# A layer norm, 16-head causal attention and an 8-expert gated feed-forward on 8 cores: redesigned start, router, maxima, last group and instruction orders

## What was changed

- Start: the own tokens' statistics are refined and normalised ahead of the other tokens' statistics, which come in parts of three blocks. Tokens and expert weights lie in DRAM so that each load is one contiguous block. All loads stay on the sync engine's queue.
- Router: fewer steps (16 instead of 20 in VectorE's list); the scores are compared with the best one in place, and the parts of the weights are the upper halves of fp32 words.
- Maxima: the split uses reductions with one input, where it was tensor-tensor steps and copies. One transpose turns them, where it was four, and four DMAs place them.
- Last group: its maxima aren't placed by DMA but added by products with a matrix `adder`; its B units are cut by tiles of 128 tokens, so that one tile's end runs while the other's is scored.
- Spread: the query and key columns are permuted, and each DMA into `rows` reads partitions at a stride of four, where it read 16 neighbours.
- The constant rows set by ScalarE are set by GpSimd; `hid` shares the memory of `gate`; 40 warming products where it was 44; all four orders are new.

```diff
...
-WARMING, WARM_AT_END = 44, 0
+WARMING = 40
...
+LAST = GROUPS - 1
+WHOLE = (((0, 0),), ((1, 0),), ((7, 0), (2, 0)), ((6, 0), (3, 0)), ((5, 0), (4, 0)))
+BY_TILE = (((0, 1), (1, 1), (3, 1)), ((2, 1), (0, 2), (6, 2)), ((1, 2), (2, 2)), ((3, 2), (4, 2)), ((5, 2), (7, 2)))
...
 PE_ORDER = """
-    T0 Q L G2 T1 T2 G5 K0 G4 K1 V0 C G1 V1 G7 G3 S0 A0.0 A0.1 G0 A0.2 S3 U1 A0.3 S1 A0.4 U0 A0.5 S2 A1.0 G6 A1.1
-    U3 U2 A1.2 D0 A1.3 U5 A1.4 M0 D1 A1.5 U4 A2.0 U7 A2.1 A2.2 U6 D2 D3 A2.3 D4 A2.4 D5 A2.5 B0.0 O D6 D7 A3.0
-    M1 P0.0 B0.1 A3.1 M2 B0.2 B0.3 P0.1 A3.2 B0.4 P0.2 B1.0 A3.3 B1.1 P0.3 B1.2 A3.4 P0.4 B1.3 A3.5 B1.4 B2.0
-    P1.0 P1.1 B2.1 M3 B2.2 P1.2 B2.3 P1.3 P1.4 B2.4 P2.0 P2.1 B3.0 P2.2 P2.3 B3.1 P2.4 B3.2 P3.0 B3.3 R1 B3.4
-    P3.1 P3.2 P3.3 P3.4 R2 R3""".split()
+    T0 G1 Q G2 G5 G0 L G4 T1 T2 G6 K0 K1 C V0 S3 G3 S2 V1 S0 G7 U6 U5 U4 A0.0 A0.1 U7 A0.2 U1 A0.3 A0.4 U0 A0.5
+    S1 A1.0 A1.1 D5 U3 A1.2 A1.3 M0 D4 D1 A1.4 A1.5 D6 A2.0 U2 A2.1 M1 D7 A2.2 A2.3 B0.0 D3 D0 D2 A2.4 A2.5 B0.1
+    A3.0 B0.2 B0.3 P0.0 P0.1 P0.2 M2 B0.4 B1.0 P0.3 A3.1 O B1.1 P0.4 B1.2 A3.2 P1.0 B1.3 B1.4 A3.3 P1.1 P1.2
+    P1.3 B2.0 A3.4 B2.1 P1.4 A3.5 B2.2 B2.3 R1 P2.0 B2.4 M3 P2.1 P2.2 P2.3 P2.4 B3.0 B3.1 R2 B3.2 P3.0 P3.1 B3.3
+    B3.4 P3.2 R3.0 P3.3 P3.4 X0 R3.1 J0 X1 J1""".split()
 DVE_ORDER = """
-    step step step step step step step step step step step step restq step step step step rest0 step step lowq
-    step low0 rest1 low1 A0.0 A0.1 A0.2 A0.3 A0.4 A0.5 m0 A1.0 A1.1 A1.2 A1.3 A1.4 A1.5 A2.0 A2.1 A2.2 m1 A2.3
-    A2.4 A2.5 o m2 A3.0 A3.1 A3.2 A3.3 z1 A3.4 A3.5 m3 z2 R1 z3 R2 R3""".split()
+    step step step step step step step restq step step step step step step step lowq step rest0 rest1 low0 low1
+    A0.0 A0.1 A0.2 A0.3 A0.4 A0.5 A1.0 A1.1 m0 A1.2 A1.3 A1.4 A1.5 A2.0 m1 A2.1 A2.2 A2.3 A2.4 A2.5 m2 A3.0 z1
+    z2 A3.1 o A3.2 A3.3 A3.4 A3.5 m3 R1 z3 R3.0 R2 Y0 R3.1 Y1 J0 J1""".split()
 ACT_ORDER = """
-    e highq G5 high0 midq G2 mid0 high1 C G4 mid1 V0 V1 G1 G7 S0 G3 G0 S3 U1 S1 S2 U0 G6 U2 U3 U5 U4 M0 U6 U7
-    B0.0 Z M1 B0.1 M2 B0.2 B0.3 B0.4 B1.0 B1.1 B1.2 B1.3 B1.4 B2.0 B2.1 M3 B2.2 B2.3 B2.4 B3.0 W1 B3.1 B3.2 B3.3
-    B3.4 W2 W3""".split()
+    root1 G1 root2 G2 highq G5 norm G0 t0 G4 e t1 midq G6 high0 high1 C mid0 mid1 S3 G3 S2 S0 G7 U6 V1 V0 U5 U7
+    U4 U1 U0 S1 U3 M0 U2 M1 B0.0 Z B0.1 B0.2 B0.3 M2 B0.4 B1.0 B1.1 B1.2 B1.3 B1.4 B2.0 B2.1 W1 B2.2 B2.3 B2.4
+    M3 W2 B3.0 B3.1 B3.2 W3.0 B3.3 B3.4 W3.1""".split()
 POOL_ORDER = """
-    dq hq h0 d0 h1 d1 S0 S1 S3 H0 S2 H1 H3 H2 H4 H5 H6 H7""".split()
+    hq dq h0 d0 h1 S3 d1 S2 S0 H6 H5 H7 H4 S1 H1 H3 H2 H0""".split()
...
+            sp.dma_start(x_sb[:, PARTS[0], :], x_own_in).then_inc(x_loaded[0], 16)
             sp.dma_start(keys_sb[:, :], keys_in).then_inc(keys_loaded, 16)
-            tokens(1)
-            tokens(2)
+            for i in (1, 2):
+                sp.dma_start(x_sb[:, PARTS[i], :], x_rest_in[i - 1]).then_inc(x_loaded[i], 16)
...
             def spread(pair, cols, done):
-                sp.dma_start(rows[FIRST:FIRST + SPREAD, pair, cols], terms[16 * pair:16 * pair + 16, :, cols])\
+                first = 64 * (pair % 2) + pair // 2
+                sp.dma_start(rows[FIRST:FIRST + SPREAD, pair, cols], terms[first:first + 61:4, :, cols])\
...
-            for g in range(GROUPS):
+            for g in range(LAST):
                 sp.wait_ge(small_copied, count(ACT_ORDER, "CM", f"M{g}"))
                 sp.wait_ge(a_scored, count(PE_ORDER, "A", f"A{g}.{NA - 1}"))
                 for r in range(2):
-                    sp.dma_start(rows[M_ROW[r]:M_ROW[r] + MP, 2 * g:2 * g + 2, 0:TOK],
-                                 m_turned[MP * r:MP * (r + 1), g % 2, :, :]).then_inc(maxima_placed[g], 16)
-
-            sp.wait_ge(o_ready, 1)
+                    for h in range(2):
+                        sp.dma_start(rows[M_ROW[r]:M_ROW[r] + MP, 2 * g + h, 0:TOK],
+                                     m_turned[16 * r + 4:16 * r + 16, g % 2, h * 64:(h + 1) * 64])\
+                          .then_inc(maxima_placed[g], 16)
+
...
             nc.gpsimd.memset(rows[96:P, :, TOK:].bitcast(F32), ONES_PAIR).then_inc(ones_ready, 1)
-
             pool.wait_ge(ones_ready, 1)
+            nc.gpsimd.memset(rows[0:FIRST, :, TOK:].bitcast(F32), ONES_PAIR).then_inc(ones_ready, 1)
+            pool.wait_ge(ones_ready, 2)
             pool.wait_ge(own_ready, 1)
             nc.gpsimd.tensor_copy(xn_t[:, :].rearrange("p (k s) -> p k s", s=P)[:, :, 0:OWN],
                                   own_t[:, :].rearrange("p (k u) -> p k u", u=OWN)).then_inc(own_placed, 1)
...
-            nc.scalar.activation(rows[0:FIRST, :, TOK:].bitcast(F32),
-                                 warm[0:FIRST, 2:3].unsqueeze(2).to_broadcast([FIRST, PAIRS, S // 2]),
-                                 ACT.Copy).then_inc(low_ones_ready, 1)
...
-                                         .rearrange("r (b h v) -> r h b v", b=4, h=2), ACT.Copy).then_inc(small_copied, 1)
+                    if g < LAST:
+                        if g > 1:
+                            act.wait_ge(maxima_placed[g - 2], 64)
+                        nc.scalar.activation(m_turned[:, g % 2, :],
+                                             ps[0:32, BANKS[what][0], 0:64].bitcast(BF16), ACT.Copy)\
+                          .then_inc(small_copied, 1)
+                    else:
+                        nc.scalar.activation(m_added[:, :, :].rearrange("r h (b v) -> r h b v", b=4),
+                                             ps[:, BANKS[what][0], 0:TOK].bitcast(BF16)
+                                             .rearrange("r (b h v) -> r h b v", b=4, h=2), ACT.Copy)\
+                          .then_inc(small_copied, 1)
...
+            nc.vector.memset(c_turned[:, :], 0.0)
+            link(nc.vector.memset(adder[:, :], 1.0))
+            for r in range(2):
+                nc.vector.memset(adder[64 * r:64 * r + 1, :], 0.0)
+            nc.vector.memset(m_words[:, :, :, :, :], 0.0)
+            nc.vector.memset(m_last[:, :, :, :], 0.0)
+            link(nc.vector.memset(mx[:, :, :, :, :], 4 * MASKED))
...
             statistics(0)
             variance(0)
+            refine(0)
+            normalise(0)
             statistics(1)
-            refine(0, PARTS[0])
-            normalise(0)
             variance(1)
             statistics(2)
             variance(2)
-            refine(1, slice(2, 8))
+            refine(1)
+            normalise(1)
+            refine(2)
             nc.vector.scalar_tensor_tensor(out=shift[:, 5:8], in0=mv[:, 5:8, 0], scalar=-1.0, in1=stat[:, 3, 5:8],
                                            op0=ALU.mult, op1=ALU.mult).then_inc(shift_ready, 1)
-            normalise(1)
 
...
+                def ranked(into, scores, best):
+
+
+                    for t in range(TILES):
+                        last = nc.vector.scalar_tensor_tensor(out=into[:, t, :], in0=scores[:, t, :],
+                                                              scalar=best[:, t:t + 1], in1=rank[:, :],
+                                                              op0=ALU.is_equal, op1=ALU.mult)
+                    then(last)
+
...
+                for m in range(MP - 1):
+                    before()
+                    rest = nc.vector.tensor_tensor(c_words[:, :, m + 1, :], c_words[:, :, m, :], c_high(m), ALU.subtract)
+                    if m + 1 < MP - 1:
+                        then(rest)
+                    else:
+                        rest.then_inc(combine_split, 1)
+                    yield
...
+                    words = m_last[:, :, :, 0:1 + MP].rearrange("p b r s -> p r b s") if g == LAST else \
+                        m_words[:, g % 2, :, :, :].rearrange("p r s b -> p r b s")
+                    parts = m_last[:, :, :, :].bitcast(BF16)[:, :, :, 1::2].rearrange("p b r s -> p r b s") \
+                        if g == LAST else \
+                        m_words[:, g % 2, :, :, :].bitcast(BF16)[:, :, :, 1::2].rearrange("p r s b -> p r b s")
+                    best = mx[:, g % 2, :, :, :]
+
+                    def part(n):
+                        return parts[:, :, :, 1 + n]
+
                     dve.wait_ge(a_used, a_reads(f"A{g}.{NA - 1}"))
-                    link(nc.vector.tensor_tensor(top[:, i, :, :], mx[:, i, 0, :, :], mx[:, i, 1, :, :], ALU.min))
-                    link(nc.vector.tensor_copy(m_part(i, 0), top[:, i, :, :]))
-                    link(nc.vector.tensor_tensor(m_rest[:, i, :, :], top[:, i, :, :], m_part(i, 0),
-                                                 ALU.subtract))
-                    link(nc.vector.tensor_copy(m_part(i, 1), m_rest[:, i, :, :]))
-                    nc.vector.tensor_tensor(m_part(i, 2), m_rest[:, i, :, :], m_part(i, 1),
-                                            ALU.subtract).then_inc(m_split, 1)
+                    nc.vector.tensor_reduce(words[:, :, :, 0], best, X, ALU.max)
```

(163 more changed lines are left out.)

262 lines of the change are left out of this document (119 added, 143 removed).

## The computation

```python
x = L0_attn_x                                  # 2 x 1024 x 128, fp32
xn = (x - mean) / sqrt(var + 1e-5)
q, k, v = split(xn @ in_proj_w.T + in_proj_b)  # 16 heads of 8
scores = where(j > i, -inf, q @ k.T * 8 ** -0.5)
s = softmax(scores) @ v @ out_proj_w.T + out_proj_b
probs = softmax(xn @ Wr)                       # 8 experts
ids, w = top_k(probs, 2); w = w / sum(w)       # combine
f = sum_e combine[:, e] * ((relu(xn @ Wg[e]) * (xn @ Wu[e])) @ Wd[e])   # inner width 256
out = x + s * silu(f)
```

## Where the time went without the edit

| | us |
|---|---|
| median of 3 runs | 83.37 |
| the three runs | 82.91, 83.37, 86.92 |
| span of the profiled execution, slowest core (core 2) | 81.6 |
| spans of its eight cores | 78.5 to 81.6 |
| TensorE matmul busy | 68.2 (84%) |
| VectorE busy | 50.4 (62%) |
| ScalarE busy | 45.6 (56%) |
| GpSimd busy | 23.7 (29%) |

### Its profile

The page is one execution under the profiler, slowest core; times in us unless marked ns, Lnnn a source line. Parts: engine busy times, 40 slices in busy tenths (PEclk is TensorE's granted clock), DMA queues, the critical chain, the costliest instruction groups (busy, mean ns, idle before and its releaser), DMA issues.

```text
span 81.6 us, 2012 instructions; the slowest of 8 cores (78.5 to 81.6 us)
## 1 busy us (share of the span) xinstructions
PE 68.2 (84%) x804; PEld 43.9 (54%) x804; DVE 50.4 (62%) x133; ACT 45.6 (56%) x72; POOL 23.7 (29%) x36
## 2 busy tenths in 40 slices
PE   0991379999892999997999999899999989999630
PEld 0990167987871544564565765565444445556220
DVE  5403968268630878999947799966775990006460
ACT  6990054479795172715205130349997998898210
POOL 5960010007314106996933985000000000000000
PEclk9999755599999999999999999999999999999998
DMA  0959999970069999994000000000000000000002
GB/s 8 153 132 229 207 361 272 131 180 12 8 93 148 122 183 160 243 238 128 10 0 0 3 0 0 0 8 0 8 2 8 0 0 11 0 8 0 0 0 64
DMA packets 3792, 6.39 MB, mean 78 GB/s; under 512 B 472, under 2 KB 1928, under 8 KB 3784
## 3 DMA queue, kind: packets, MB, share of 16 engines
q1 hardware_dynamic: 3640, 6.21, 36.1%
q10 hardware_dynamic: 144, 0.07, 0.3%
HBM read 4.15 MB, written 0.13 MB: 52 GB/s over the span
## 4 chain that ended last, share of the span: by engine, by line
PE 51%; DVE 26%; DMA 12%; issue 3%; ACT 2%; SPq 2%; DVEq 0%
PE ps L870 12%; PE ps L983 9%; PE ps L921 8%; DMA x_sb<-x 7%; DVE mx L724 7%; DMA rows<-terms 5%; PE ps L952 5%; PE ps L901 5%; DVE mx L728 5%; PE ps L827 2%; DVE m_parts L739 2%; DVE m_parts L738 2%; PE ps L929 2%; DVE m_rest L736 2%; PE ps L937 2%
## 5 line engine op out<-in xcount | busy, mean ns | idle before, releaser
L724 DVE TENSOR_REDUCE mx<-ps 128x2 f32<-128x1024 f32 (+1 forms) x18 | 18.0, 1042 | 6.8 <-PE ps L929 6.3
L542 ACT ACTIVATE probs<-ps 128x896 f32<-128x896 f32 (+1 forms) x20 | 17.6, 930 | 6.1 <-PE ps L967 6.1
L442 POOL TENSOR_TENSOR hid<-gate,up_sb 128x256 f32<-128x256 f32 x16 | 11.2, 727 | 3.9 <-ACT up_sb L503 3.9
L921 PE MATMUL ps<-rows 64*64 64x512 bf16 (+2 forms) x96 | 8.8, 362 | 3.0 <-DMA rows<-terms 1.5
L983 PE MATMUL ps<-probs,v_all 128*9 128x256 f32 (+7 forms) x256 | 10.4, 287 | 0.0
L503 ACT ACTIVATE up_sb<-ps 128x512 f32<-128x512 f32 x8 | 4.7, 596 | 9.4 <-PE ps L870 8.5
L870 PE MATMUL ps<-own_t,w_g 128*128 128x256 f32 x32 | 9.7, 436 | 0.0
L870 PE MATMUL ps<-weighed,w_u 128*128 128x256 f32 x32 | 8.8, 402 | 0.0
L728 DVE TENSOR_REDUCE mx<-ps 128x1 f32<-128x512 f32 (+1 forms) x12 | 6.7, 598 | 3.4 <-PE ps L929 2.3
L901 PE MATMUL ps<-hid,w_d 128*128 128x256 f32 x32 | 8.4, 395 | 0.0
L921 PEld LDWEIGHTS ps<-rows 64*64 64x64 bf16 x96 | 2.8, 103 | 9.7 <-issue 4.5
(11 more groups left out here) (112 smaller groups left out, 93.2 us busy)
## 6 DMA issues: line engine op xcount, KB each, us to landing
rows<-terms SPq DMA_DIRECT2D x6, 240.0 KB, 6.6
w_g<-w_gate SPq DMA_DIRECT2D x4, 256.0 KB, 7.6
w_u<-w_up SPq DMA_DIRECT2D x4, 256.0 KB, 9.0
w_d<-w_down SPq DMA_DIRECT2D x2, 512.0 KB, 9.4
x_sb<-x SPq DMA_DIRECT2D x2, 192.0 KB, 6.0
rows<-terms SPq DMA_DIRECT2D x2, 144.0 KB, 3.8
end_sb<-end_in SPq DMA_DIRECT2D x1, 193.0 KB, 5.2
rows<-terms SPq DMA_DIRECT2D x2, 96.0 KB, 2.9
```

Source lines behind the costliest of these rows:

```text
L442: nc.gpsimd.tensor_tensor(hid[:, e, half], gate[:, e, half], up_sb[:, (n - 1) % 3, half], ALU.mult)\
L542: nc.scalar.activation(probs[:, n % PROBS, :, 0:cols], ps[:, bank:bank + 2, 0:cols], ACT.Exp, scale=SCALE).then_inc(exp_done, 1)
L724: nc.vector.tensor_reduce(mx[:, g % 2, piece, :, pb], ps[:, bank:bank + 2, 0:keys], X, ALU.max, negate=True).then_inc(a_used, 1)
L921: last = nc.tensor.matmul(ps[64 * h:64 * (h + 1), BANKS[what][r], 0:keys], rows[side, 2 * g + h, 64 * pb:64 * (pb + 1)], rows[side, 2 * g ...
```

## Measured

The kernel now needs 3.0% less time.

| | before | after |
|---|---|---|
| median | 83.30 us (4 runs) | 80.73 us (4 runs) |
| ratio to before, 95% interval | | 0.9701 (0.9664 to 0.9739) |
| span of the profiled execution | 81.6 us | 78.6 us |
| first scoring unit begins | 26.42 us | 29.48 us |
| from there to the last product with the values | 49.19 us | 43.46 us |

The kernel became 3.0% faster; 80.0 us was forecast.

What follows compares the result with a forecast made beforehand. Up to 26.4 us a chain of own tokens, key terms and their move into rows was taken to bound the kernel, then TensorE alternating with VectorE's maxima. +2.6 - 4.6 - 1.0 = -3.0 took 83.0 to 80.0 us, range 77.0 to 82.6.

Steps and rivals of the forecast that it cites:

- +2.6 for the later scoring: Before the first scoring unit: scoring starts at 29.0 us instead of 26.4, key terms 4 us later less what is given back.
- -4.6 for the stretch: From the first scoring unit on: 49.2 us less 5.6 for moved products plus 1.0 for adder products, 44.6 us.
- Five products leave the stretch that TensorE bounds: Gate and up products moved ahead of the first scoring unit, 1.13 us each at full clock, take 5.6 us off the stretch.
- The price of it, the key terms 4 us later: Before scoring: key products stand behind four more gate products, so the key terms come an estimated 4 us later.
- 1.4 us of that given back by the strided spread and the own tokens: Before scoring: the strided spread may save 1 us of the rows' 4.30 us transfer, own tokens going first 0.4 us.
- The short split is worth 2 us in each of the first groups: Maxima on VectorE: three short reductions take 0.8 us instead of 2.9, so VectorE keeps pace, 2 us per first group.
- The adder products cost 1 us: Last group: adding its maxima by products costs TensorE about 1 us by estimate.
- The end by tiles, minus 1.0 us: After the last scores: only one tile's division, projection and gating follow, which saves 1.0 us.
- The strongest way to the slower side: Slow gate products hold scoring to 31.5 us, VectorE's maxima set the rest: 85.1 us; slower by over 2% given 0.10.

## Looking back

### Why the prediction was right, and where its terms missed

The redesigned kernel took 80.73 us where 83.30 us was before, 2.6 us or 3.0% less; 80.0 us was forecast. The change can be taken apart in two steps. Everything but the instruction orders, put into the kernel with the orders of before, brought it to 81.72 us, 1.6 us less. On the slowest core that was an earlier first scoring unit (26.42 to 25.22 us) and a shorter end (5.99 to 5.55 us); the stretch between them stayed as it was (49.19 and 49.03 us). The new orders brought the other 1.0 us. They moved five gate and up products and two that spread the experts' weights ahead of scoring, so that scoring began 4.3 us later and the stretch became 5.6 us shorter. In the new order the short split of the maxima counts: with the five-step split put back alone the kernel took 81.76 us, 1.0 us more. It isn't a third share, since the three overlap. Reading the spread from 16 neighbouring partitions again took 80.99 us, 0.3 us more, which its interval does not tell from nothing (ratio to before 0.9755, 0.9669 to 0.9841, against 0.9701). The contiguous loads, the order of the statistics, the shorter router and the end by tiles were not taken apart, and these runs come from other chips than the 80.73 us, each with an interval of about one per cent to either side.

The forecast of the sum was luck in part. Its terms were +2.6 for the later scoring, -4.6 for the stretch and -1.0 for the end, -3.0 together. On the slowest core they measured +3.06, -5.73 and -0.33, again -3.0: three misses of 0.5, 1.1 and 0.7 us cancelled.

- **Five products leave the stretch that TensorE bounds, for 5.6 us.** Right in kind, and close in size. Against the orders of before in the same kernel, the stretch from the first scoring unit to the last product with the values went from 49.03 to 43.46 us. TensorE was busy 48.20 of the 49.03 us there, so only less work in it could shorten it by so much. The five products are 5.1 us of that; two of the products that spread the experts' weights are another 1.0, and 0.9 us more idle time takes some back.
- **The price of it, the key terms 4 us later.** Right for the moved products: with the old orders scoring began at 25.22 us, with the new at 29.48, 4.3 us later. The net of both, 1.3 us in those two traces, is a small difference of two large terms. Over the medians of the eight cores it is 0.6 us, with scoring at 24.4 and at 29.4 us. It is not idle time that was filled: from 16 us to scoring TensorE idled 0.22 us with either order. The 1.5 us wait for the rows' transfer in the kernel before had gone with the rest of the change. Why the same products cost less ahead of scoring than in the stretch stays open.
- **1.4 us of that given back by the strided spread and the own tokens.** About the right sum, but not by the ways that were named: with the orders of before the new kernel scored at 25.22 us, 1.2 us earlier than the kernel before. With the new orders the spread is off the path. The own tokens were turned at 9.20 us where it was 9.51 on the slowest core, but on five other cores it had been 7.42 to 8.67 us. What the new start did was to make the cores alike. All eight now turn at 9.20 us, and with the orders of before they score within 1.6 us of each other (23.6 to 25.2 us), where it was 3.1 us (23.3 to 26.4 us). As the time is that of the slowest core, this is a good part of the gain.
- **The short split is worth 2 us in each of the first groups.** This step is mis-sized, and it was given no term of its own in the sum. It measured 1.0 us in all, and 1.1 us of the stretch on every core. That is what the stretch fell beyond the forecast (43.46 us against 44.6). Before, five dependent steps took 2.9 us in one group, since single steps were stretched up to 1.19 us while GpSimd multiplied; four reductions took 0.16 to 0.18 us each. In the new order with the old split only one step was stretched (0.57 us), so the order itself had already avoided most of the collision. The Trainium skill, SBUF — State Buffer, section "Who interferes with whom", says that a VectorE step with two inputs in SBUF contends with a GpSimd step that reads SBUF, and that a reduction does not on trn2. The rows agree: the step of 1.19 us has two such inputs and ended 0.03 us behind a GpSimd product that reads SBUF, and none of the four reductions of the new split took over 0.18 us, with a GpSimd product running beside them as well.
- **The adder products cost 1 us.** About right: they are 1.8 us of TensorE's busy time, of which the single turn of the maxima gave back about 0.4 (1.5 before, 0.7 and 0.4 us after). With the orders of before, TensorE's busy time in the stretch rose by 1.0 us in all, 47.20 to 48.20.
- **The end by tiles, minus 1.0 us.** It gave 0.3 us (5.99 to 5.66). Halving the columns shortens no step by half: VectorE's reciprocal and product took 0.20 us each where they took 0.22 and 0.24, and the last tile goes through as many dependent steps as both tiles did. Its transposes also waited 0.4 us for the first tile's copy out of their PSUM bank.
- **The strongest way to the slower side, scoring held back to 31.5 us.** It did not come: scoring began at 29.48.

What the forecast did not see is larger than its errors. The change moved a 3.50 us memset from ScalarE to GpSimd, and it ran from 5.49 us, just as VectorE normalised the own tokens. Two overlapping steps of 0.35 us each took 3.36 and 3.17, TensorE idled from 6.04 to 9.20 us, and its granted clock stood at 0.52 from 10 to 16 us, at the lower of its levels for nearly all of it. With the memset later the two steps took 0.60 us together and scoring began at 26.60 us instead of 29.48, 77.83 us in all in the one execution of five whose clock was undisturbed. The other four took 81.23 to 83.76 us, so as it stands the later memset is no gain. The kernel before had a like idle time (3.05 us, until 9.51 us) and clock (0.50), so none of this shows in the comparison of the two. Taking the own tokens first brought the slowest core 0.3 us of the 3.1 (9.51 to 6.38 us) that it could. The Trainium skill, SBUF — State Buffer, "Who interferes with whom", has the rule: a `tensor_scalar` can enter a mode that needs the port pair it shares with GpSimd, whoever is first holds the pair for the whole instruction, and the other fully blocks. The trace agrees: the memset began 0.22 us ahead of the two steps, and they ended 0.15 us behind it.

### What to carry to other kernels

Where one engine is busy 98% of a stretch, independent work moved ahead of it shortens the stretch and is paid for in a later start. Count both: here a stretch shorter by 5.6 us cost 4.3 us, and the kernel won 1.0. Where the slowest core sets the time, look at how far the cores lie apart as well: the redesigned start drew the cores' first scoring units from 3.1 us apart to 1.6 with the old orders, and to 1.2 with the new. Before an early step is scheduled on VectorE, look at what GpSimd does in the same microseconds; a long memset of constants there can cost more than the reordering brings, and it is easily put later. Splitting a short tail by tiles pays little when a step of half the columns takes nearly as long (0.20 us instead of 0.22 and 0.24), and each tile needs a PSUM bank of its own.

### What the runs showed of the hardware

- Keeping TensorE's clock up through the start went with a slower kernel. With 68 warming products instead of 40, the clock was 1.00 on core 1 and 0.98 on core 3 from 10 to 16 us; from 16 us on it was 0.81 on core 3 to the end of the dense part, and in the four other executions all eight cores had means of 0.83 to 0.85 and spans of 83.0 to 83.5 us. The kernel whose clock sat near the lower level until 16 us had none of this in four runs (means 0.945 to 0.988, spans 77.4 to 78.7 us). With the late memset, in between, one execution of five was free of it. The kernel before, beside these runs, had cores at 0.87 to 0.90 in 3 of 14 executions, so a lower clock also comes without a change to the start; what brings it was not taken apart further.
- The Trainium skill, TensorE: Matmul & The Clock Gate, Part 1, tells of a peak-current limit that takes a die to 13/16 of the clock once three of its cores run dense matmuls. The figure agrees with the 0.81 here (13/16 is 0.8125). Its reach does not quite: in one execution cores 2 and 3 were held at 0.84 and 0.83 while cores 0 and 1 of their die had 0.979 and 0.995.
- The stride of four in the source partitions made a transfer of 144 KB land in 2.4 us instead of 3.5, and one of 96 KB in 2.1 instead of 2.7.
- A core's granted clock can read 1.00 while its products run at the lower level: with the orders of before, the slowest core read 1.00 from 10 to 16 us, but its gate products took 2.05 us at 12.15 us and 1.91 us at 15.28 us, against 1.03 us later. The duration of a known product is the safer sign.
- Two VectorE steps of 128 x 128 fp32 values, 0.35 us each, took 3.36 and 3.17 us beside a GpSimd memset of 16 x 4096 fp32 values, which took 3.50 us.
